# Causal attention of a fused two-layer decoder: masks and reciprocal on ScalarE, quantisers shared with VectorE, maxima ahead of the quotient

### What is the reference?

```python
def _act_fake_quant(x, clip_factor):                       # block 3, on the whole tensor
    scale = sigmoid(clip_factor) * jnp.max(jnp.abs(x)) / 127.0
    return jnp.clip(_ste_round(x / scale), -128.0, 127.0) * scale
xq = _act_fake_quant(x, clip_x[0])
gate = xq @ _weight_fake_quant(w_gate).T
up   = xq @ _weight_fake_quant(w_up).T
h = _act_fake_quant(silu(gate) * up, clip_down[0])
...
# block 4: causal softmax attention, 16 heads of 8
scores = where(kpos <= qpos, q @ k.T / sqrt(8), -inf)
out = (softmax(scores) @ v) @ Wo.T
...
# the whole
x = x + _L0_attn_ref(_layernorm(x), ...)
x = x + _L0_xattn_ref(_layernorm(x), ctx, ctx, ...)
x = x + _L0_ffn_ref(_layernorm(x), ...)
x = x + _L1_attn_ref(_layernorm(x), Wq, Wk, Wv, Wo)
x = x + _L1_xattn_ref(ctx, _layernorm(x), mask, ...)
x = x + _L1_ffn_ref(_layernorm(x), weight, bias)
```

### Which lines change?

- Causal `masked` moves from GpSimd (2 instructions of 128x512 for each batch row) to ScalarE (8 of 128x128, read from PSUM), one half in the odd and one in the even slot. TensorE makes q, k, v of a batch row from an input turned a slot pair earlier, ahead of turning the next one.
- The reciprocal of the row sums (`rden`) moves from VectorE to ScalarE, as Ln and then Exp of its negative.
- In odd slots VectorE does the next maxima ahead of the quotient, and in even slots ahead of the normalisation of the next input. TensorE does the output projection behind the turned maxima.
- The first quarter of the input quantiser and the first five batch rows of the hidden quantiser move from GpSimd to VectorE, in fused form; the causal pipeline begins two slots later in its own count (u from -7 on), with three unread matmuls in each early odd slot.
- The 6-bit rounding of the last weight (`fp6` of `f1w`) moves out of the start of the hidden layer into four causal slots (u = -2, 0, 2, 4), and its turning to u = 33.

```diff
--- before.py
+++ after.py
@@ -431,11 +431,12 @@
             def pair(ph, u, causal, before):
                 us, on_s, on_t = u + 1, 0 <= u + 1 < NU, 0 <= u < NU
                 if on_s:
-                    pe_until.wait_ge(ph + "_qkz", 2 * (us // 2) + 2)
+                    pe_until.wait_ge(ph + "_qkz", 2 * (us // 2) + (1 if causal else 2))
                     pe_until.wait_ge(ph + "_mx", us)
                     if us == 0:
                         pe_until.wait_ge(*before[0])
                 if on_t:
+                    pe_until.wait_ge(ph + "_qkz", 2 * (u // 2) + 2)
                     pe_until.wait_ge(ph + "_P", u)
                     if u == 0:
                         pe_until.wait_ge(*before[1])
@@ -542,13 +543,14 @@
                             pe_until.wait_ge("x_P", NU)
                         put(BB[2 * c][0:m, :], wguT[:, c, 0:m], xqT[:, :])
                         put(BB[2 * c + 1][0:m, :], wguT[:, CH + c, 0:m], xqT[:, :]).then_inc(s_("b_gu"), 1)
-                pe_until.wait_ge("w_fp6", 1)
-                transpose(M[0][:, 0:T], f1d[:, :], ident[:, :]).then_inc(s_("w_psum"), 1)
                 whole_max(M[2], sc[:, 6:7], "b_hmax", "b_hrow", "b_htop", "b_hgmax")
 
             def causal_attention():
                 pe.wait_ge(s_("in_l"), IN_L)
-                for u in range(-9, NU + 4):
+                pe_until.wait_ge("c_scale", 1)
+                for u in range(-7, NU + 4):
+                    if u < 0 and u % 2:
+                        unread(3)
                     pair("d", u, True, (("b_h", G * CH), ("b_h", G * CH)))
                     if 0 <= u < NU:
                         shift("d", u)
@@ -557,7 +559,7 @@
                         if 0 <= c < B:
                             pv("d", c)
                     else:
-                        f = (u + 9) // 2
+                        f = (u + 7) // 2
                         if 0 <= f < B:
                             pe_until.wait_ge("c_hq", f + 1)
                             pe_until.wait_ge("c_down", f)
@@ -566,25 +568,24 @@
                                 last = put(M[1][:, 0:D], hq[f % 2][0:m, c, :], wdT[0:m, c, :],
                                            start=c == 0, stop=c == CH - 1)
                             last.then_inc(s_("c_pe"), 1)
+                        f = (u + 3) // 2
+                        if 0 <= f < B:
+                            pe_until.wait_ge("d_xT", f + 1)
+                            pe_until.wait_ge("d_qkz", 2 * f)
+                            put(M[0][:, T:2 * T], SQ["a1_q"], xcT[f % 2][:, 0, :])
+                            put(M[0][:, 2 * T:3 * T], SQ["a1_k"], xcT[f % 2][:, 0, :])
+                            put(M[0][:, 3 * T:4 * T], xcT[f % 2][:, 0, :], SQ["a1_v"]).then_inc(s_("d_v"), 1)
                         f = (u + 5) // 2
                         if 0 <= f < B:
                             pe_until.wait_ge("d_xn", f + 1)
-                            pe_until.wait_ge("d_vz", f - 1)
+                            pe_until.wait_ge("d_qkz", 2 * (f - 1))
                             pe_until.wait_ge("d_xT", f)
-                            pe_until.wait_ge("w_sb", 5)
                             transpose(M[0][:, 0:T], xn_all[:, f, :], ident[:, :]).then_inc(s_("d_T"), 1)
-                        c = (u - 3) // 2
-                        if 0 <= c < B:
-                            project("d", c, "a1_o")
-                        f = (u + 3) // 2
-                        if 0 <= f < B:
-                            pe_until.wait_ge("d_xT", min(f + 2, B))
-                            pe_until.wait_ge("d_qkT", f)
-                            put(M[0][:, T:2 * T], SQ["a1_q"], xcT[f % 2][:, 0, :])
-                            put(M[0][:, 2 * T:3 * T], SQ["a1_k"], xcT[f % 2][:, 0, :])
-                            put(M[0][:, 3 * T:4 * T], xcT[f % 2][:, 0, :], SQ["a1_v"]).then_inc(s_("d_v"), 1)
                     if 0 <= u + 1 < NU:
                         turn_max("d", u + 1, ("b_h", G * CH))
+                    c = (u - 3) // 2
+                    if u % 2 and 0 <= c < B:
+                        project("d", c, "a1_o")
                     first_latent(u)
 
 
@@ -657,7 +658,7 @@
                     l_in(0)
                 if u == 28:
                     pe_until.wait_ge("l_lcT", 2)
-                    pe_until.wait_ge("d_vz", B)
+                    pe_until.wait_ge("d_qkz", 2 * B)
                     put(M[0][:, :], lcT[0][:, 0, :], lwq[:, :]).then_inc(s_("l_qk"), 1)
                     put(M[1][:, :], lcT[0][:, 0, :], lwkv[:, 0:INNER]).then_inc(s_("l_qk"), 1)
                 if u == 29:
@@ -673,8 +674,11 @@
                     pe_until.wait_ge("l_va", 1)
                     pe_until.wait_ge("l_qkn", 1)
                     l_turn(0, 0, 1)
+                    pe_until.wait_ge("d_mTs", NU)
+                    pe_until.wait_ge("w_fp6", 1)
+                    transpose(M[2][:, 0:T], f1d[:, :], ident[:, :]).then_inc(s_("w_psum"), 1)
                 if u == 34:
-                    pe_until.wait_ge("d_mTs", NU)
+                    pe_until.wait_ge("w_sb", 5)
                     pe_until.wait_ge("l_qkn", 2)
                     l_turn(0, 1, 2)
                     pe_until.wait_ge("l_va", 2)
@@ -912,9 +916,24 @@
                         act_until.wait_ge("b_h", (g - 1) * CH + c + 1)
                         a(silu[c][0:m, :], BB[2 * c][0:m, :], ACT.Silu, scale=gscale[0:m, c:c + 1])\
                             .then_inc(s_("b_silu"), 1)
-                act_until.wait_ge("w_psum", 3)
-                a(f1T[:, :], M[0][:, 0:T], ACT.Copy).then_inc(s_("w_sb"), 1)
                 nc.scalar.preload_act_table_set("natural_log_exp_and_others")
+
+            def masked(f, i):
+
+                act_until.wait_ge("d_S", 2 * (f - 2) + 2)
+                act_until.wait_ge("d_ST", 2 * (f - 2) + 2)
+                if f < 2:
+                    act_until.wait_ge("x_ST", NU)
+                for g in range(GH):
+                    last = a(qkz[f % 2][:, i, g, :], M[0][:, (1 + i) * T:(2 + i) * T], ACT.Copy, scale=head_of[:, g:g + 1])
+                last.then_inc(s_("d_qkz"), 1)
+
+            def reciprocals(c):
+                act_until.wait_ge("d_pv", c + 1)
+                act_until.wait_ge("d_oT", c)
+                a(rden[:, :], OB[:, T:2 * T], ACT.Ln).then_inc(s_("d_rd"), 1)
+                act_until.wait_ge("d_rd", 2 * c + 1)
+                a(rden[:, :], rden[:, :], ACT.Exp, scale=-1.0).then_inc(s_("d_rd"), 1)
 
             def causal_attention():
                 for u in range(-5, NU + 4):
@@ -936,6 +955,11 @@
                         value_rows("d", f, M[0][:, 3 * T:4 * T], "x_pv")
                     if 0 <= u + 1 < NU:
                         shift_row("d", u + 1)
+                    if u % 2 == 0 and 0 <= (u - 2) // 2 < B:
+                        reciprocals((u - 2) // 2)
+                    f, i = (u + 3) // 2, u % 2
+                    if 0 <= f < B and u >= -3:
+                        masked(f, i)
                     first_latent(u)
 
             def l_exps(c, v):
@@ -1002,6 +1026,8 @@
                     l_rsqrt(0)
                     l_vals(0, 0, 0)
                 if u == 33:
+                    act_until.wait_ge("w_psum", 3)
+                    a(f1T[:, :], M[2][:, 0:T], ACT.Copy).then_inc(s_("w_sb"), 1)
                     act_until.wait_ge("d_pv", B)
                     l_turned(0, 0, 1)
                 if u == 34:
@@ -1169,7 +1195,7 @@
 
             def hidden_layer():
                 p.memset(hT[:, CH - 1, :], 0.0).then_inc(s_("h_clear"), 1)
-                for g in range(G):
+                for g in range(1, G):
                     quantised_x(g)
                 pool.wait_ge(s_("c_scale"), 1)
 
@@ -1178,10 +1204,10 @@
                 pool_until.wait_ge("a_Y", B)
                 for t in va:
                     p.memset(t[:, :, :, LD:LD + 1], 1.0).then_inc(s_("va_clear"), 1)
-                for u in range(-11, NU + 5):
+                for u in range(-9, NU + 5):
                     if u % 2:
-                        f = (u + 11) // 2
-                        if 0 <= f < B:
+                        f = (u + 9) // 2
+                        if 5 <= f < B:
                             inverse = sc[:, 11:12].rearrange("p (c t) -> p c t", c=1).broadcast_to([128, CH, T])
                             pool_until.wait_ge("c_hq", f)
                             link(p.tensor_tensor(hq32, hT[:, :, f * T:(f + 1) * T], inverse, ALU.mult))
@@ -1190,13 +1216,9 @@
                             pool_until.wait_ge("c_pe", f - 1)
                             p.tensor_scalar(hq[f % 2], hq32, -RNE, 1.0, ALU.add, ALU.mult).then_inc(s_("c_hq"), 1)
                     else:
-                        f = (u + 8) // 2
+                        f = (u + 6) // 2
                         if 0 <= f < B:
                             rstd("c_mom", "c_rs", f + 1, mom[:, f, 1:2], (rs[:, f, 0:1], rs[:, f, 1:2]))
-                        f = (u + 2) // 2
```

(81 more changed lines are left out.)

### Where does the old version spend its time?

One profiled execution on the slowest core, in us unless ns is written; L12 is line 12 of the kernel. 1 busy time (PEld: TensorE's weight loads), 2 busy tenths in 40 slices (PEclk: granted clock), 3 DMA queues, 4 the chain that ended last, 5 costly groups with the idle time before them and its releaser, 6 DMA issues.

```text
span 798.9 us, 21582 instructions
## 1 busy us (share of the span) xinstructions
PE 693.8 (87%) x8592; PEld 457.1 (57%) x8592; DVE 619.9 (78%) x1452; ACT 376.2 (47%) x724; POOL 359.7 (45%) x569
## 2 busy tenths in 40 slices
PE   4799999989999974358888897999999999999995
PEld 4356655556666651125555564666667766666673
DVE  7757999986999978647999876477777777777765
ACT  2466666433444433213333345566665665665640
POOL 5246767563445526475677442233333433333320
PEclk9889999999999996559999999999999999999998
DMA  8100000000000000000000000000000000000000
GB/s 260 63 2 3 2 2 2 3 1 3 2 2 3 3 2 0 0 1 2 2 3 2 3 2 2 1 2 5 4 5 7 5 5 4 5 4 6 5 5 9
DMA packets 8646, 8.84 MB, mean 11 GB/s; under 512 B 1186, under 2 KB 7266, under 8 KB 8420
## 3 DMA queue, kind: packets, MB, share of 16 engines
q1 hardware_dynamic: 8548, 7.47, 3.1%
HBM read 6.42 MB, written 1.05 MB: 9 GB/s over the span
## 4 chain that ended last, share of the span: by engine, by line
PE 60%; DVE 28%; issue 6%; POOL 3%; ACT 2%; DMA 0%; SPq 0%; ACTq 0%; POOLq 0%; DVEq 0%
PE M L278 18%; PE sA L278 18%; PE OB L278 11%; PE sB L278 7%; DVE mx L1443 5%; DVE big L1413 4%; PE M L644 3%; DVE rden L1377 3%; DVE mm_hl L1450 2%; DVE fitr L1431 2%; DVE xn_all L1288 2%; DVE mm_hl L1451 2%; PE M L718 1%; DVE big L1502 1%; DVE hmax L1505 1%
## 5 line engine op out<-in xcount | busy, mean ns | idle before, releaser
L878 ACT ACTIVATE probs<-sB 128x1024 f32<-128x1024 f32 x64 | 65.5, 1024 | 79.7 <-PE sB L278 79.7
L1443 DVE TENSOR_REDUCE mx<-sA 128x8 f32<-128x1024 f32 x64 | 78.1, 1220 | 24.8 <-PE sA L278 23.5
L1217 POOL TENSOR_TENSOR big<-big,lr 128x512 f32<-128x512 f32 x48 | 48.7, 1042 | 69.9 <-ACT lr L980 69.9
L1078 POOL TENSOR_SCALAR rs<-mom 128x1 f32<-128x1 f32 (+1 forms) x100 | 19.5, 195 | 126.3 <-DVE mom L1285 120.3
L278 PE MATMUL sA<-zz,qk 32*128 32x512 f32 x256 | 76.3, 671 | 0.0
L278 PE MATMUL sB<-zz,qk 32*128 32x512 f32 x256 | 75.4, 663 | 0.0
L1142 POOL TENSOR_TENSOR zz<-qk,head_sb 128x512 f32<-128x512 f32 x64 | 65.2, 1039 | 12.0 <-ACT qk L934 10.8
L278 PE MATMUL M<-lwkv,xcT 128*128 128x512 f32 x128 | 65.5, 613 | 0.0
L1082 POOL TENSOR_TENSOR rs<-rs,halves 128x1 f32<-128x1 f32 (+1 forms) x100 | 56.8, 568 | 8.3
L278 PE MATMUL OB<-probs,vz 128*32 128x128 f32 x1536 | 51.9, 275 | 3.4 <-DVE oT L1381 2.4
L1288 DVE TENSOR_SCALAR xn_all<-x_res,mom,rs 128x128 f32<-128x128 f32 x80 | 44.4, 578 | 9.0 <-POOL rs L1082 9.0
(11 more groups left out here) (279 smaller groups left out, 1817.8 us busy)
## 6 DMA issues: line engine op xcount, KB each, us to landing
x_res<-x_dram SPq DMA_DIRECT2D x4, 256.0 KB, 4.0
wide_sb<-wide_in_dram SPq DMA_DIRECT2D x1, 1024.0 KB, 6.2
out_dram<-x_res SPq DMA_DIRECT2D x16, 64.0 KB, 1.5
lwkv<-l_wkv_dram SPq DMA_DIRECT2D x1, 512.0 KB
sqx_sb<-sq_x_dram SPq DMA_DIRECT2D x1, 384.0 KB, 6.3
rope_sb<-rope_in_dram SPq DMA_DIRECT2D x1, 320.0 KB, 9.0
sqd_sb<-sq_d_dram SPq DMA_DIRECT2D x1, 256.0 KB
lwq<-l_wq_dram SPq DMA_DIRECT2D x1, 256.0 KB
```

Of the source, the lines that this page charges most:

```text
L878: a(half_of(probs_of(ph, c), u), sB[:, :].rearrange("p (h t) -> p h t", t=T), ACT.Exp, scale=SCALE)\
L1217: p.tensor_tensor(qkn[n % 2][:, k, :].rearrange("p (h e) -> p h e", e=LD), qkr[n % 2][:, k, :].rearrange("p (h e) -> p h e", e=LD), spanne ...
L1443: v.tensor_reduce(mx[hf][:, :], sA[:, :].rearrange("p (h t) -> p h t", t=T), AX.X, ALU.max)\
```

### What were the times without the change?

| | |
|---|---|
| median of 3 runs | 799.86 us (798.02 to 800.85) |
| the profiled execution | 800.67 us, span 798.9 us |
| busy share: PE, DVE, ACT, POOL | 87%, 78%, 47%, 45% |
| cross attention ends, hidden layer's input scale ready | 304.3 us |
| hidden layer's output scale ready | 330.4 us |
| granted TensorE clock, 340 to 360 us | 0.50 |
| granted clock, 370 to 480 us | 1.00 |
| busy in 400 to 410 us (inside the causal block) | PE 8.56, DVE 9.46, ACT 4.22, POOL 7.17 |
| one batch row there, from turned maxima at 402.65 us to those at 411.26 us | 8.61 us |

### What happened to the run time?

The kernel now needs 2.8% less time.

The changed kernel takes 777.07 us (median of 4 runs, 776.67 to 777.94) against 799.33 us, a ratio of 0.9722 (95% interval 0.9702 to 0.9743), 22.3 us less. Its profiled execution took 776.67 us, with a span of 774.9 us. With the reciprocal put back on VectorE three of ten executions were slow ones, at a lower clock (811.89 to 819.24 us): time and ratio given for it are those of the other seven, and its profile is of one of the three (812.72 us).

The account below looks back on a forecast made before the run. TensorE was taken to set the causal block's pace, with two holes in each batch row. Terms of -12, -2.5, -8 and +1.5 us summed to -21 us from 799.33, predicting 779 us, range 772 to 788.

Parts of the forecast that it names:

- Masks on GpSimd stretch VectorE's small instructions: Causal even slot: TensorE waits 0.78 us for maxima whose 8-column split takes 0.96 us on VectorE during GpSimd's masks; hole closes.
- TensorE's wait for ScalarE's copy in the odd slot closes: Causal odd slot: TensorE waits 0.67 us for ScalarE's copy of the turned input; the change removes this hole.
- A batch row of 7.5 us, 12 us over eleven rows: Causal block: a batch row falls from 8.61 to 7.5 us, 1.1 less, over about eleven rows: -12 us.
- about 0.35 us of return: Causal batch row: about 0.35 us comes back, since the projection waits for the quotient and ScalarE is nearly full.
- The reciprocal's move counted among what closes the gaps: Causal block: taking 0.94 us of reciprocal off VectorE was listed among the removals expected to close TensorE's two holes.
- ScalarE nearly full, 2 us for the masks and 0.6 us for the reciprocal: Causal row on ScalarE: eight mask copies cost an estimated 2 us, the reciprocal 0.6 us, beside some 4 us.
- The forecast's strongest way to a slower kernel: Causal block: ScalarE becomes the pace at about 9.7 us a row, ending near 803 us; slower was given 0.03.
- The hidden layer 2.5 us shorter: Hidden layer: VectorE starts near 309 instead of 312.9 us, then follows ScalarE's pace of about 4.3 us a group: -2.5 us.
- From the scale to the first scores 8 us shorter: Output scale to first causal scores: VectorE rows under 3 us replace GpSimd's 3.5, pipeline one row shorter: -8 us.
- The rounding comes back as 1.5 us in the first causal slots: First causal slots: the last weight's rounding, moved from the hidden layer's start, costs +1.5 us there.
- The sum: Whole kernel: causal rows -12, hidden layer -2.5, scale to first scores -8, rounding +1.5; together -21 us.

### Why was the prediction right on the time, and which of its steps were not?

**The main cause.** The kernel went from 799.33 to 777.07 us; 779 us had been forecast, in a range of 772 to 788. Two things made it: the causal attention's rows got shorter because the head masks left GpSimd, and the stages ahead of them lost work that stood in their way. The first is shown by putting it back: with the masks on GpSimd again the changed kernel takes 796.0 us and a batch row 9.4 us instead of 7.68. In the old order of the odd slots (quotient ahead of the next maxima, output projection ahead of turning them) it is 789.27 us against 774.25, and a row of 8.47 us against 7.38. The kernel before had 8.61, so without the masks' move the other moves inside the rows bring 0.14 us. The second is shown in part by putting the quantisers and the rounding back (783.1 us, so about 6 of the 22 us), and by the stages of the trace: the hidden layer went from 26.16 to 22.70 us, and from its output scale to the first causal maxima from 21.69 to 12.78 us.

**Masks on GpSimd stretch VectorE's small instructions: right.** The prediction read from the kernel before that TensorE waited 0.78 us for the maxima of the even slot, whose 8-column split took 0.96 us on VectorE beside GpSimd's masks. After the change each of the two instructions of the split takes 0.17 us and the wait is gone. With the masks put back they took 0.80 and 0.96 us, and ended within 0.06 us of the ends of GpSimd's two 128x512 instructions. The Trainium skill's page "GPSIMD Engine Reference", section "Specifications", says that GpSimd shares its SBUF interfaces with VectorE, with contention where an instruction of VectorE has two SBUF inputs or runs in a two-port mode. The traces agree for the second small instruction (two SBUF inputs), which goes from 0.17 to 0.96 us, and for the reduction of 1,024 columns from PSUM just ahead, which keeps its 1.2 us. The first, a cast with one SBUF input, was held as well (0.17 to 0.80 us); whether it ran in a two-port mode no trace shows.

**TensorE's wait for ScalarE's copy in the odd slot closes: right.** It was 0.67 us ahead of the projections to q, k and v. Made from an input turned a row earlier, they no longer wait for it. By itself that brought little: with the masks still on GpSimd, in the old order, the row was only 0.14 us shorter than before the change, and another wait of 0.47 us opened in this slot, for the odd maxima, whose cast then ran beside GpSimd's quantiser.

**A batch row of 7.5 us, 12 us over eleven rows: right in mechanism, too large.** The row is 7.68 us, and the eleven rows gave 9.5 us. The prediction had put about 0.35 us of return down to the projection, which would wait for the quotient behind the maxima, and to a nearly full ScalarE. A return of that size is real: with the old order put back in the odd slots, and all else as changed, the row was 7.38 us and the eleven rows took 81.1 us instead of 84.6; the whole took 774.25 us, with an interval that overlaps the change's. Its cause is another one, as the projection doesn't wait in the changed kernel. The odd slot can't be shorter than the chain from turned maxima over scores, reduction and split to the next turned maxima, 3.46 us. With the projection inside the slot and the reciprocal on VectorE the slot took just that, and TensorE even waited 0.23 us for the maxima; with the reciprocal on ScalarE it took 3.67 us. Taking the projection's 0.4 us out of this slot gave 3.47 us, so it gained between nothing and 0.2 us, while the even slot, where TensorE is the limit, went from 3.76 to 4.21 us. The prediction's row was 0.2 us too short: all the moves but the order came to 7.38 us, and the order took 0.3 of that back.

**The reciprocal's move counted among what closes the gaps: wrong.** In the old order of the odd slots, with the masks on ScalarE, the reciprocal on VectorE costs nothing in the whole: that kernel took 773.3 us (ratio 0.9663, interval 0.9625 to 0.9701), against 774.25 us (0.9694, 0.9673 to 0.9716) with the reciprocal on ScalarE and 777.07 (0.9722, 0.9702 to 0.9743) for the full change. Its 0.96 us fit into time that VectorE spends waiting for the scores. Only in the new order (next maxima ahead of the quotient, projection behind the turned maxima) does it matter: behind the maxima it delays the projection by 0.95 us, and the kernel took 802.07 us. The new order thus made the reciprocal's move necessary, and the two together gave back about 4 us.

**ScalarE nearly full, 2 us for the masks and 0.6 us for the reciprocal: right.** Four of a row's eight mask copies take 1.12 us, Ln and Exp 0.28 and 0.31 us, and ScalarE is busy for 7.6 of 10 us. The forecast's strongest way to a slower kernel, ScalarE setting the pace at 9.7 us a row, didn't come.

**The hidden layer 2.5 us shorter: right in mechanism, too small.** It was 3.5 us, and with the quantisers and the rounding put back the layer took 26.2 us, as in the kernel before. VectorE began 4.0 us earlier in the layer, as forecast; the pace behind that was 4.0 us a group and not the 4.3 of the forecast (before, 3.9). Rounding and quantiser weren't put back apart.

**From the scale to the first scores 8 us shorter: right in size, off in how much each of its causes gave.** It was 7.8 us to the first scores (19.0 to 11.2). The prediction gave GpSimd's pace of 3.5 us a row and its masks as what is removed, and a pipeline one row shorter. VectorE did take a row in 2.6 us, but with that quantiser put back on GpSimd, at its 3.5 us a row, the stretch up to the first maxima was 14.94 us, only 2.2 more than with the change. The other 6.7 us of the 8.9 gained up to there came from the rest: in that kernel the first scores hang on two of GpSimd's quantised rows, while before the change they hung on five and on the masks that GpSimd made behind them. How the shorter pipeline and the masks share the 6.7 us wasn't measured apart; the masks alone put back on GpSimd, with the first quantised rows on VectorE, cost 0.8 us there.

**The rounding comes back as 1.5 us in the first causal slots: the size about right, the stage wrong.** It costs 1.1 us (15.37 against 14.25 us for four slots without it). Yet these slots got 3.1 us shorter: before, they ran at a granted clock of 0.50 (1.2 GHz) from 349 to 362 us, behind 19 us in which TensorE had been busy for 4.1; after, the clock was 0.87 on the mean of the first 13 us (between 1.2 and 2.4 GHz), behind 7.7 busy us of 11. The prediction had no term for it. Whether the unread matmuls put into the early slots raised the clock, or the shorter wait, wasn't tried, nor what they cost: ahead of the first scores each three of them take about 1.5 us of TensorE.

**The handover to the latent block: not foreseen.** The sum had nothing for the last slots of the block, and they got 3.4 us longer. The first latent products (of the block that follows) need the bank that ScalarE's last mask copies read, and these stand behind the turned maxima's copy and the reciprocal:

```profile
453.58 1.10 PE L278 MATMUL M<-lwq,xcT 128*128 128x512 f32 x2 [2.13 <-ACT zz L928]
```

That slot takes 7.80 us instead of 5.63. With the masks on GpSimd it was 5.31.

**How near the total came is in part luck.** In the traces a row gain that was 2.5 us too large and the 3.4 us lost in the last slots were made up by the first slots, 4.6 us better than forecast at the higher clock, by 1.9 us more than forecast in the hidden layer and behind it, and by code that hadn't changed (the span's first 304 us were 2.2 us shorter in this trace, and moved by up to 3.7 us among the traces).

### What carries over to other kernels?

Moving elementwise work off GpSimd can pay more than its own time, where VectorE has short instructions on the critical path: look for instructions of few columns whose time varies, and for ends that coincide with GpSimd's. Before moving an instruction off an engine, look whether that engine is idle just where the result is needed; here a reciprocal of 0.95 us was free in one order and cost 25 us in the other. And test a reordering apart from the moves it comes with: here the order lost 3.5 us over eleven rows, and that hid behind a gain of 22 us.

### What did the runs show of the hardware?

- An 8-column instruction of VectorE, 0.17 us by itself, took up to 1.07 us (a cast) and up to 0.96 us (with two SBUF inputs) beside GpSimd's two-input instruction of 1.04 us, and ended with it. In 370 to 470 us of the kernel before, 18 of 48 such instructions took 0.33 to 1.07 us, and all 18 ended within 0.06 us of the end of one of GpSimd's: as far as these rows show they aren't slowed but held until the other is done.
- Idle time alone didn't tell where the clock falls. With the masks on GpSimd TensorE was busy for 15.9 of 20 us and kept a granted clock of 1.00 (2.4 GHz); with the reciprocal behind the maxima it was busy for 17.3 of 20 us, partly at the lower clock, with a mean of 0.84 (between the levels of 1.2 and 2.4 GHz), in the one execution that was traced (812.72 us). Its matmuls last longer at the lower clock, so part of its longer busy time is the clock's. The stretches of the two kernels:

```profile
400.00:420.00 20.00, 15.89 (x336) 10.60 (x332) 15.52 (x35) 8.74 (x19) 12.27 (x22) 1.00 0.01 2
```

```profile
400.00:420.00 20.00, 17.28 (x288) 10.74 (x280) 13.78 (x35) 10.49 (x31) 7.29 (x16) 0.84 0.01 2
```
